# Transposing the FFN's input rows in 32x32 blocks on VectorE instead of on TensorE, with new instruction orders

**Profiler page.** How to read it: one execution, slowest core, us unless ns; L and a number is a source line. 1 busy time by engine, 2 the same in 40 slices (tenths; PEclk the granted TensorE clock), 3 DMA queues, 4 the chain that set the end, 5 groups by cost and what they waited for, 6 DMA issues and landing times.

```text
span 1032.8 us, 13028 instructions
## 1 busy us (share of the span) xinstructions
PE 1007.9 (98%) x5213; PEld 830.4 (80%) x5213; DVE 659.0 (64%) x830; ACT 312.8 (30%) x468; POOL 235.5 (23%) x181
## 2 busy tenths in 40 slices
PE   4999999999999999999999999999999999999996
PEld 3867678889888888889898788888888888888885
DVE  5966767598543685543858557866686687477622
ACT  2424334132431322422253423413441433143300
POOL 0000000423202122020312033343333323232411
PEclk9999999999999999999999999999999999999998
DMA  9997764765104353033344146646562755464321
GB/s 365 404 332 287 262 229 145 282 233 191 49 8 165 114 204 122 1 117 129 142 156 140 47 153 234 229 145 222 190 213 92 249 171 183 137 228 154 113 79 65
DMA packets 54428, 180.23 MB, mean 175 GB/s; under 512 B 5872, under 2 KB 6432, under 8 KB 54368
## 3 DMA queue, kind: packets, MB, share of 16 engines
q1 hardware_dynamic: 45152, 146.33, 41.4%
q0 software_dynamic: 9072, 33.03, 8.5%
q10 hardware_dynamic: 144, 0.03, 0.0%
HBM read 145.72 MB, written 33.64 MB: 174 GB/s over the span
## 4 chain that ended last, share of the span: by engine, by line
PE 95%; DMA 2%; DVE 1%; SPq 1%; ACT 0%; issue 0%; DVEq 0%; ACTq 0%
PE pairA L1420 8%; PE pairA L1421 8%; PE pairA L1422 8%; PE pairD L1420 7%; PE pairD L1421 7%; PE pairD L1422 7%; PE pairC L1420 7%; PE pairC L1421 7%; PE pairC L1422 7%; PE pairB L1420 6%; PE pairB L1422 6%; PE pairB L1421 6%; DMA w_raw<-in_wqkv 2%; PE pairB L1625 1%; PE pairB L1552 1%; PE pairC L1465 1%
## 5 line engine op out<-in xcount | busy, mean ns | idle before, releaser
L956 POOL TENSOR_TENSOR res<-res,row_bc 128x1024 f32<-128x1024 f32 x32 | 83.7, 2627 | 87.7 <-DMA res<-x_dram 79.0
L943 POOL TENSOR_TENSOR xr<-xr,row_bc 128x1024 f32<-128x1024 f32 x32 | 81.4, 2551 | 90.4 <-DMA xr<-in_x 89.9
L1420 PE MATMUL pairD<-w_hi,h_hi 128*128 128x256 f32 (+1 forms) x256 | 87.0, 340 | 0.0
L1421 PE MATMUL pairD<-w_lo,h_hi 128*128 128x256 f32 (+1 forms) x256 | 86.6, 338 | 0.0
L1422 PE MATMUL pairD<-w_hi,h_lo 128*128 128x256 f32 (+1 forms) x256 | 86.3, 337 | 0.0
L948 POOL DMA_DIRECT2D x_dram<-xr x32 | 18.2, 568 | 259.2 <-DVE xr L1326 259.2
L1117 ACT ACTIVATE w_hi<-w_sum 128x1024 fp32r<-128x1024 f32 x32 | 33.9, 1059 | 118.9 <-DVE w_sum L1370 118.6
L1421 PE MATMUL pairA<-w_lo,h_hi 128*128 128x256 f32 (+1 forms) x192 | 65.0, 338 | 0.0
L1420 PE MATMUL pairA<-w_hi,h_hi 128*128 128x256 f32 (+1 forms) x192 | 64.8, 338 | 0.0
L1422 PE MATMUL pairA<-w_hi,h_lo 128*128 128x256 f32 (+1 forms) x192 | 64.8, 337 | 0.0
L1420 PE MATMUL pairC<-w_hi,h_hi 128*128 128x512 f32 x160 | 63.1, 394 | 0.0
(11 more groups left out here) (358 smaller groups left out, 2551.9 us busy)
## 6 DMA issues: line engine op xcount, KB each, us to landing
wm<-in_wmod SPq DMA_DIRECT2D x40, 512.0 KB, 5.6
xr<-in_x SPq DMA_DIRECT2D x34, 512.0 KB, 3.9
z_cols<-in_x_cols SPq DMA_DIRECT2D x32, 512.0 KB, 6.1
x_dram<-xr POOLq DMA_DIRECT2D x32, 512.0 KB, 3.2
xs<-x_dram SPq DMA_DIRECT2D x32, 512.0 KB, 4.4
w2t<-in_w2t SPq DMA_DIRECT2D x32, 512.0 KB, 4.4
res<-x_dram SPq DMA_DIRECT2D x32, 512.0 KB, 6.4
out_y<-res POOLq DMA_DIRECT2D x31, 512.0 KB, 3.2
```

The source lines that it names most:

```text
L943: nc.gpsimd.tensor_tensor(xt, xt, row_bc[:, :], ALU.add).then_inc(residual_made, 1)
L956: nc.gpsimd.tensor_tensor(rt, rt, row, ALU.add).then_inc(residual2_made, 1)
L1420: nc.tensor.matmul(out, left[0], right[0], start=first, stop=False, skip_group_check=True)
L1421: nc.tensor.matmul(out, left[0], right[1], start=False, stop=False, skip_group_check=True)
```

**Old kernel.**

- time, median of 3 runs: 1035.94 us (1035.78 to 1035.96)
- span of the profiled execution: 1032.8 us
- mean granted TensorE clock: 0.997
- TensorE busy (PE): 1007.9 us (98%)
- VectorE busy (DVE): 659.0 us (64%)
- ScalarE busy (ACT): 312.8 us (30%)
- GpSimd busy (POOL): 235.5 us (23%)
- moved by transfers: 180.23 MB, 175 GB/s

**Computes.**

```python
h = _layernorm(x) * (1 + ca) + sa
x = x + ga * attn(h, Wqkv, bqkv, Wo, bo)      # one head of 256
h = _layernorm(x) * (1 + cb) + sb
x = x + gb * ffn(h, weight, bias, lora_A, lora_B, starts)
# ffn: h @ weight.T + bias, plus a LoRA term of rank 16 chosen per half sequence
```

**Patch.** The normalization moves from VectorE to ScalarE (scale 1/std and bias -mean/std, the bias made by GpSimd). ScalarE then stores the group's rows to a DRAM scratch `z_dram`, SyncE loads them back with the 32-row blocks laid out on partitions (LZ, four transfers of 256 KB), and VectorE transposes them in place in 32x32 blocks (TZ). T leaves TensorE's list. AF and HL2 now read SBUF instead of PSUM; the features come out in a permuted order, and the FFN weights, LoRA A and two columns of `wmod` are permuted on the host to match. There are two row buffers from the fourth group on. FG writes its product back to its PSUM pair instead of to `gated`, and FA, not FG, lets go of the pair. The order lists of all engines are new from the last attention block on, found by a search that took the work of VectorE, ScalarE and the transfers as a fifth longer than the trace has it.

```diff
+SECOND = 3
+QUAD = 32
...
-        gated = sb("gated", [P, 2 * BANK])
-        sb("spacer", [P, 6 * 256])
+        xs_two = [xs, sb("xs_more", [P, 2, H])]
+        sb("spacer", [P, 2 * 256])
...
-                eng.wait_ge(y_gated, f_no(*i) + 1)
+                eng.wait_ge(y_made, f_no(*i) + 1)
+        def xs_place(n):
+            return n % 2 if n >= SECOND else 0
...
+        def xs_cols(n, half):
+            x = xs_two[xs_place(n)][:, half, :]
+            return x.rearrange("p (g c i) -> p c g i", g=2 * P // QUAD, c=4)
...
+                    elif n == SECOND:
+                        sp.wait_ge(o_done, QT * B)
                     else:
-                        sp.wait_ge(h_turned, 2 * n)
+                        sp.wait_ge(h_lo_made, 2 * xs_before(n) + 2)
...
+                elif what == "LZ":
+                    n = i[0]
+                    at = xs_place(n)
+                    sp.wait_ge(st_z[at], 16 * xs_turn(n))
+                    rows = z_dram[n * 2 * P:(n + 1) * 2 * P, :].rearrange("(g i) (h a f) -> a i h g f", i=QUAD, h=2, a=4)
+                    for a in range(4):
+                        dst = xs_two[at][a * QUAD:(a + 1) * QUAD, :, :].rearrange("p h (g f) -> p h g f", g=2 * P // QUAD)
+                        sp.dma_start(dst, rows[a]).then_inc(ld_z[at], 16)
...
+                elif what == "NM":                       # ScalarE
+                    for k in range(2):
+                        act.wait_ge(ld_xs[at][k], 16 * xs_turn(n))
+                        x = xs_two[at][:, k, :]
+                        nc.scalar.activation(x, x, ACT.Identity, bias=nb[:, 1, k:k + 1],
+                                             scale=rstd[:, 1, k:k + 1]).then_inc(x_normed, 1)
+                    act.wait_ge(x_normed, 2 * n + 2)
+                    act.dma_start(z_dram[n * 2 * P:(n + 1) * 2 * P, :].rearrange("(k p) f -> p k f", p=P),
+                                  xs_two[at][:, :, :]).then_inc(st_z[at], 16)
...
-                        part = ps[:, cc * 2 * P:(cc + 1) * 2 * P]
-                        nc.scalar.activation(part, part, ACT.Identity, bias=modT[:, PLACE[SB], b, ct:ct + 1],
+                        nc.scalar.activation(x[:, cc, :, :], x[:, cc, :, :], ACT.Identity, bias=modT[:, PLACE[SB], b, ct:ct + 1],
...
+                    if b > 0:
+                        act.wait_ge(f_done, f_no(b - 1, j, 1, r) + 1)
...
-                elif what == "NM":                       # VectorE
-                    for k in range(2):
-                        nc.vector.tensor_scalar(xs[:, k, :], xs[:, k, :], mv[:, k, 0:1], rstd[:, 1, k:k + 1],
-                                                ALU.subtract, ALU.mult).then_inc(x_normed, 1)
+                elif what == "TZ":                       # VectorE
+                    n, half = i
+                    at = xs_place(n)
+                    dve.wait_ge(ld_z[at], 16 * 4 * xs_turn(n))
+                    x = xs_two[at][:, half, :]
+                    nc.vector.transpose(x, x).then_inc(h_turned, 1)
                 elif what == "HL2":
-                    nc.vector.tensor_tensor(h_tile(h_lo, n, half), ps[:, :].rearrange("p (c n) -> p c n", c=4),
-                                            h_tile(h_hi, n, half).bitcast(F32), ALU.subtract).then_inc(h_lo_made, 1)
+                    dst, hi = (h_tile(h, n, half).rearrange("p c (g i) -> p c g i", i=QUAD) for h in (h_lo, h_hi))
+                    nc.vector.tensor_tensor(dst, xs_cols(n, half), hi.bitcast(F32), ALU.subtract).then_inc(h_lo_made, 1)
...
-                    nc.vector.tensor_tensor(res[:, slot, :], res[:, slot, :], gated[:, :], ALU.add).then_inc(y_made, 1)
+                    nc.vector.tensor_tensor(res[:, slot, :], res[:, slot, :], ps[:, :], ALU.add).then_inc(y_made, 1)
...
-                elif what == "T":                        # TensorE
-                    n, half = i
-                    pe.wait_ge(x_normed, 2 * n + 2)
-                    for cc in range(4):
-                        for k in range(2):
-                            ct = 4 * half + cc
-                            last = nc.tensor.transpose(ps[:, (2 * cc + k) * P:(2 * cc + k + 1) * P],
-                                                       xs[:, k, ct * P:(ct + 1) * P], ident)
-                    last.then_inc(h_turned, 1)
```

More of the change, by code:

```diff
@@ L390 @@
     ("LN", 0, 5), ("LN", 0, 6), ("LN", 0, 7), ("LT", 0, 1, 0), ("LT", 0, 1, 1), ("LT", 0, 1, 2), ("LT", 0, 1, 3),
-    ("LWq", 0, 0), ("LWq", 0, 1), ("Lwm", 1, 0), ("Lwm", 1, 1), ("Lwm", 1, 2), ("Lwm", 1, 3), ("LW", 0),
-    ("LN", 1, 0), ("Lwm", 1, 4), ("Lwm", 1, 5), ("Lwm", 1, 6), ("Lwm", 1, 7), ("LN", 1, 1), ("Lwm", 2, 0),
-    ("Lwm", 2, 1), ("Lwm", 2, 2), ("Lwm", 2, 3), ("LN", 1, 2), ("LT", 1, 0, 0), ("LT", 1, 0, 1), ("LT", 1, 0, 2),
-    ("LT", 1, 0, 3), ("Lwm", 2, 4), ("Lwm", 2, 5), ("LN", 1, 3), ("Lwm", 2, 6), ("Lwm", 2, 7), ("LN", 1, 4),
@@ L395 @@
-    ("Lwm", 3, 0), ("Lwm", 3, 1), ("SW", 1, 0), ("Lwm", 3, 2), ("Lwm", 3, 3), ("LN", 1, 5), ("LBC", 1, 0),
-    ("Lwm", 3, 4), ("Lwm", 3, 5), ("Lwm", 3, 6), ("Lwm", 3, 7), ("LN", 1, 6), ("Lwm", 4, 0), ("Lwm", 4, 1),
-    ("LN", 1, 7), ("RS_", 0), ("Lwm", 4, 2), ("Lwm", 4, 3), ("LN", 2, 0), ("Lwm", 4, 4), ("RS_", 1), ("Lwm", 4, 5),
-    ("SW", 1, 1), ("Lwm", 4, 6), ("Lwm", 4, 7), ("LN", 2, 1), ("LBC", 1, 1), ("Lwm", 5, 0), ("Lwm", 5, 1),
-    ("Lwm", 5, 2), ("Lwm", 5, 3), ("LN", 2, 2), ("Lwm", 5, 4), ("Lwm", 5, 5), ("LN", 2, 3), ("Lwm", 5, 6),
[14 rows of a table removed]
@@ L414 @@
-    ("LW2", 1, 0), ("LRES", 0, 1, 0, 0), ("LW2", 1, 1), ("LRES", 0, 1, 0, 1), ("LRES", 0, 0, 1, 0),
[10 rows of a table removed]
-    ("LRES", 3, 0, 1, 0), ("LRES", 3, 0, 1, 1), ("LRES", 3, 1, 1, 0), ("LRES", 3, 1, 1, 1),
+    ("LWq", 0, 0), ("LWq", 0, 1), ("Lwm", 1, 0), ("Lwm", 1, 1), ("Lwm", 1, 2), ("Lwm", 1, 3), ("LW", 0), ("LN", 1, 0),
+    ("Lwm", 1, 4), ("Lwm", 1, 5), ("Lwm", 1, 6), ("Lwm", 1, 7), ("LN", 1, 1), ("Lwm", 2, 0), ("Lwm", 2, 1),
+    ("Lwm", 2, 2), ("Lwm", 2, 3), ("LN", 1, 2), ("LT", 1, 0, 0), ("LT", 1, 0, 1), ("LT", 1, 0, 2), ("LT", 1, 0, 3),
@@ new lines @@
+    ("Lwm", 2, 4), ("Lwm", 2, 5), ("LN", 1, 3), ("Lwm", 2, 6), ("Lwm", 2, 7), ("LN", 1, 4), ("Lwm", 3, 0),
+    ("Lwm", 3, 1), ("SW", 1, 0), ("Lwm", 3, 2), ("Lwm", 3, 3), ("LN", 1, 5), ("LBC", 1, 0), ("Lwm", 3, 4),
+    ("Lwm", 3, 5), ("Lwm", 3, 6), ("Lwm", 3, 7), ("LN", 1, 6), ("Lwm", 4, 0), ("Lwm", 4, 1), ("LN", 1, 7), ("RS_", 0),
+    ("Lwm", 4, 2), ("Lwm", 4, 3), ("LN", 2, 0), ("Lwm", 4, 4), ("RS_", 1), ("Lwm", 4, 5), ("SW", 1, 1), ("Lwm", 4, 6),
+    ("Lwm", 4, 7), ("LN", 2, 1), ("LBC", 1, 1), ("Lwm", 5, 0), ("Lwm", 5, 1), ("Lwm", 5, 2), ("Lwm", 5, 3),
@@ L426 @@
+    ("LN", 2, 2), ("Lwm", 5, 4), ("Lwm", 5, 5), ("LN", 2, 3), ("Lwm", 5, 6), ("Lwm", 5, 7), ("LN", 2, 4),
[26 rows of a table added]
+    ("LRES", 3, 0, 1, 1), ("LRES", 3, 1, 0, 0), ("LRES", 3, 1, 0, 1), ("LRES", 3, 1, 1, 0), ("LRES", 3, 1, 1, 1),
 ]
@@ L462, in sem @@
             return ctx.enter_context(nc.semaphore(name))
+        z_dram = nc.dram_tensor("z_dram", [B * S, H], F32, kind="Internal").ap()
         x1_dram = nc.dram_tensor("x1_dram", [B * S, H], F32, kind="Internal").ap()
@@ L492, in build_block @@
         rstd = sb("rstd", [P, 2, 2])
-        power = sb("power", [P, 4])
-        eps = sb("eps", [P, 4])
+        fixed = sb("fixed", [P, 8])
+        power, minus = fixed[:, 0:4], fixed[:, 4:6]
+        eps_nb = sb("eps_nb", [P, 8])
+        eps, nb = eps_nb[:, 0:4], eps_nb[:, 4:8].rearrange("p (s k) -> p s k", s=2)
         var = sb("var", [P, 4])
@@ L575, in build_block @@
         ld_w = [sem(f"ld_w{i}") for i in range(6)]
-        ld_xs = [sem(f"ld_xs{i}") for i in range(2)]
+        ld_xs = [[sem(f"ld_xs{i}{k}") for k in range(2)] for i in range(2)]
+        st_z = [sem(f"st_z{i}") for i in range(2)]
+        ld_z = [sem(f"ld_z{i}") for i in range(2)]
+        nb_made = sem("nb_made")
         ld_rows = [sem(f"ld_rows{i}") for i in range(STATS)]
@@ L739, in wait_emptied @@
                 eng.wait_ge(wo_row_made, 1)
-            elif what == "T":
-                eng.wait_ge(h_lo_made, 2 * i[0] + i[1] + 1)
             elif what == "Q":
@@ L762, in wait_emptied, with xs_turn, xs_before @@
             else:
-                eng.wait_ge(y_gated, f_no(*i) + 1)
+                eng.wait_ge(y_made, f_no(*i) + 1)
+        def xs_place(n):
+            return n % 2 if n >= SECOND else 0
+        def xs_turn(n):
+            return sum(xs_place(k) == xs_place(n) for k in range(n + 1))
+        def xs_before(n):
+            return max((k for k in range(n) if xs_place(k) == xs_place(n)), default=-1)
+        def xs_cols(n, half):
+            x = xs_two[xs_place(n)][:, half, :]
+            return x.rearrange("p (g c i) -> p c g i", g=2 * P // QUAD, c=4)
         def h_tile(h, n, half):
@@ L831, in step @@
                         row = b * S + t * P
-                        sp.dma_start(xs[:, k, :], x1_dram[row:row + P, :]).then_inc(ld_xs[k], 16)
```

(69 more changed lines are left out.)

**Outcome.** The kernel now needs 1.5% more time.

The changed kernel takes 1049.58 us (median of 4 runs, 1049.16 to 1055.36) against 1035.86 us, 13.7 us or 1.3% more by the medians. Over all runs the ratio is 1.0147, 95% interval 1.0122 to 1.0171: slower. The forecast was 1012 us. The profiled execution is the longest of the four, 5.8 us above their median, with a span of 1053.6 us, so its trace holds some 6 us more than a median run.

What follows compares the result with a forecast made beforehand. The prediction took TensorE to be the bound where the change acts: 1036 us less 28 for the transposes plus 4 of waits gives 1012 us, 8 times in 10 between 1006 and 1026.

Steps and rivals of the forecast that it cites:

- TensorE bounds the FFN, and only its own stream counts: From 700 to 900 us TensorE is always busy at clock 1.00, so only work leaving its stream or delaying it matters.
- the transposes are worth 28 us, nearly all on the path: In TensorE's stream, sixteen pairs of transposes at about 1.75 us each make 28 us, nearly all saved.
- the longer way through DRAM is mostly hidden, about 4 us of waits in all: Two row buffers give each group several 11 us output steps to cover its store and reload; about 4 us of waits remain.
- some 15 us of transfers per group: Per group, two stores at about 3.2 us and two loads at about 4.4 us per 512 KB add some 15 us.
- The place named for the 4 us: Waits of about 4 us where the first four groups are made, sharing one buffer until the last attention block ends.
- All else that changed, the new lists first, was put at nothing: VectorE and ScalarE have idle time for the exchanged work; no cost was given for it or for new orders.
- The way to slower that was named: Reloads queue behind weight and residual loads: 40 us of waits against 28 saved, 1048 us; chance of slower 0.07.

**Why the prediction was wrong.**

**Main cause.** The changed kernel is slower because TensorE, which had hardly ever waited behind the start of the kernel, now waits: in the profiled executions its idle time rose by 36.5 us (24.9 to 61.4) while its busy time fell by 15.7. (The profiled execution of the changed kernel is 5.8 us longer than its median, so a median run has less of this.) Two things make the waits. The round trip of each row group through DRAM costs 16.5 us: with store and reload left out the kernel took 1033.08 us instead of 1049.58. What else changed costs about 22 us more: those 1033.08 us stand against the 1011 us (1035.0 less 24.1) at which the old kernel would run without its transposes, by the run that left out seven of each eight and took 1013.92 us. Saved 24, paid 16.5 and 22: some 14 us more, as measured (13.7). The 16.5 are measured by taking the round trip out; the 22 are a difference of two runs, so that the sum closes proves nothing about their cause, and 6 of them are traced to one below.

**That TensorE bounds the FFN, and only its own stream counts: held.** The changed kernel, the one without the round trip and the one that also has entries moved at the FFN's start took spans of 1053.6, 1032.3 and 1023.7 us in the profiled executions, and TensorE idled 61.4, 45.9 and 39.9 us in them; the rest of the differences is its busy time, 992.2, 986.4 and 983.8 us, longer where its clock fell.

**That the transposes are worth 28 us, nearly all on the path: somewhat too much.** What a pair takes in TensorE's stream, 1.75 us, was read rightly: with one transpose of each eight left in the old kernel it is 0.22 us, so sixteen pairs give back 24.5 us of that stream (an estimate from one group's rows). But that run became only 21.1 us shorter, so about 24 for all the transposes; it has two new waits of TensorE, 2.3 us for `w_sum` where the FFN begins and 0.7 us for VectorE's gate product.

**That the longer way through DRAM is mostly hidden, about 4 us of waits in all: this step failed; the round trip alone cost 16.5 us.** Its length was judged about rightly, some 15 us of transfers per group; the medians are 6 to 7 us for the store, 2.5 for four issues and about 6 for the reload. Its slack was not. The place named for the 4 us, where the first four groups are made as the last attention block ends, was the right one, but from 500 to 650 us TensorE idled 17.7 us more than before (18.7 against 1.0). The first group's way in the changed kernel, by the chain of waits (start, us, what):

```profile
555.23 2.37 ACT xs L1073 x2
557.62 9.33 DMA z_dram<-xs
566.97 0.66 SPq L857
...
568.34 0.63 SPq L857
569.02 7.03 DMA xs<-z_dram
576.07 2.37 DVE xs L1320 x2
578.49 1.13 DVE h_lo L1365
579.66 0.68 PE pairA L1472
```

In it the store is `z_dram<-xs`, the reload `xs<-z_dram`. 18.5 us pass from the end of the normalization (557.6) to the block transposes (576.07). The prediction compared this with the FFN steps that TensorE still has ahead, and with VectorE's idle share. But VectorE runs its list in order. While it stands at the transposes, the low part of the softmax (the h_lo of line 1365) stands behind them, and TensorE waits 2.8 us for that, not for the group. Of TensorE's waits in the trace only one, of 5.9 us, is put down to a group's own low part. Over 560 to 1000 us VectorE stood so for 40.5 us:

```profile
DVE xs L1320 <- DMA xs<-z_dram: 33.5, 7, 9.2
...
DVE xs_more L1320 <- DMA xs_more<-z_dram: 7.0, 2, 5.6
```

SyncE does the same with loads: it stands at a reload until the store has landed, and the weight and residual loads behind it go out later. The Trainium skill, "DMA: Bandwidth & Descriptors", section on the anatomy of one DMA, says of the transfer engines that they do not wait themselves: "any semaphore wait happens on the issuing sequencer before dispatch". The section is on transfers that GpSimd issues; the trace agrees for those of SyncE, which waited in the changed kernel 91.9 us at these reloads from 560 to 1000 us:

```profile
SPq L857 <- DMA z_dram<-xs: 55.1, 8, 10.6
...
SPq L857 <- DMA z_dram<-xs_more: 36.8, 6, 12.1
```

That lateness and not the amount of traffic is the main price is shown by two runs that each took away a part. Without the store the kernel took 1034.76 us, though each reload then landed later at the median (6.9 and 7.5 us, against 5.7 and 6.0). With the same bytes reloaded in pieces of 4 KB instead of 512 bytes it took 1038.86, with the transfer engines still 84% busy from 650 to 950 us (86% in the changed kernel). Together the two give back 25.5 us of a 16.5 us cost. And the time goes with VectorE's waits at the reloads: 40.5 us in the changed kernel, 30.4 with the long pieces, 11.2 without the store.

**All else that changed, the new lists first, was put at nothing: the second step that failed.** The prediction said of the moved work that VectorE and ScalarE have the idle time, and nothing of the new orders. The 22 us that stay without the round trip lie mostly between 500 and 650 us, where that run has TensorE idle for 15.1 us (1.0 before) and a clock of 0.97 and 0.86 from 550 us on. The old lists, with only seven of each eight transposes left out, leave it idle for 3.3 us there at a clock of 1.00. Read from the lists: the transposes and weight steps that had stood between the last attention steps are gone or moved, so TensorE meets what it waits for sooner, and five weight steps now stand back to back right ahead of the first FFN step. In the changed kernel the last of them needs a PSUM pair that VectorE begins to empty only at 651.26 us: in its list the statistics of the fourth group stand ahead of that, their rows cannot be loaded before the last attention product has ended, and the fifth weight tile lands only then. TensorE waits 8.5 us, and its products come at the lower clock until 658.4 us. The instructions of the weight steps are the same in both kernels; only their places differ. Starting the first FFN step two weight steps earlier gave 6.0 us in the kernel without the round trip (1033.08 to 1027.08) and nothing in the kernel with it (1050.61), where the reload of the third group then made TensorE wait 4.4 us at the same place. The other 16 of the 22 us are seen in the trace of that 1027.08 us kernel as fourteen waits of 0.4 to 3.4 us, 16.4 in all. Their cause stays open: how much belongs to the lists and how much to the longer work of ScalarE (312.8 to 356.2 us), to the slower low part on VectorE (1.33 to 1.55 us a tile instead of 1.21) or to the normalization's new place was not tried. That PSUM pairs are held until the residual is added was not tried alone either, but no wait of TensorE in the changed kernel's trace is put down to that addition.

**The way to slower that was named, reloads that bring each of the sixteen groups 2.5 us late, gave 1048 us, close to the time measured; that is luck.** It put 40 us on reloads, and 16.5 were the round trip's; the other 22 had no part in it.

**What to carry to other kernels.**

Work taken off a full engine pays only as long as the engine's list stays full: price the new order too, above all the stretch where one stage hands over to the next, and the clock that a long wait costs. A transfer put into an in-order list is priced not by the share that its engine idles but by what stands behind it in every list that waits for it. To learn what a removal can bring at most, shorten the work in place and keep every order and wait, as the run with one transpose of eight did.

**What the runs showed of the hardware.**

A 128x1024 float32 transpose in 32x32 blocks took VectorE 1.22 us, as much as a pass of the gate over the same tile (1.22 us). It moves nothing between blocks, and the reload was there to do so. The Trainium skill, "VectorE: DVE Perf Modes", section on the three transpose paths, says of this path that it gives independently transposed 32x32 blocks and no full 128x128. This case agrees: VectorE's part was cheap, and the way through DRAM that permuted the blocks cost 16.5 us.

One issue on SyncE of 256 KB took 0.63 us with pieces of 512 bytes and 0.43 us with pieces of 4 KB, and up to 2.87 and 1.18 us at the worst; the median landing was about the same (5.9 against 5.5 us over all reloads), the slowest 12.7 against 9.2.

Records of the old transposes last 0.27 us each, but eight of them take 0.87 us from the first start to the start of the next eight (in the kernel before, 702.89 to 703.76 us for group 7). The second eight:

```profile
703.76 1.04 PE L1552 MATMUL pairA<-consts,xs 128*128 128x128 f32 x8
```

The distance from start to start is the cost, not a record's length.
